# Attention scores from fp32 q and k, head group innermost, in place of three products of fp16 parts

**Profiler page.** One profiled execution on the slowest core, in us unless ns is written; L12 is line 12 of the kernel. 1 busy time (PEld: TensorE's weight loads), 2 busy tenths in 40 slices (PEclk: granted clock), 3 DMA queues, 4 the chain that ended last, 5 costly groups with the idle time before them and its releaser, 6 DMA issues. The chain is left out here.

```text
span 762.9 us, 28921 instructions
## 1 busy us (share of the span) xinstructions
PE 649.4 (85%) x11249; PEld 532.1 (70%) x11249; DVE 528.8 (69%) x1407; ACT 477.8 (63%) x974; POOL 363.7 (48%) x284
## 2 busy tenths in 40 slices
PE   0086889988898888878998759999999999999997
PEld 0065767776777677766777547777777777777775
DVE  2859768767888787878878755666666666666663
ACT  1165644764576546754576556777777777777774
POOL 2132323432243323432343206777777777777775
PEclk9996866767777767786668659999999999999999
DMA  8400000000000000000000010101010011110011
GB/s 258 137 22 9 18 16 0 14 14 14 0 14 14 14 0 14 14 14 14 0 14 15 4 44 1 28 28 27 27 27 27 27 27 27 27 27 27 27 29 41
DMA packets 22847, 21.06 MB, mean 28 GB/s; under 512 B 1328, under 2 KB 18000, under 8 KB 22688
## 3 DMA queue, kind: packets, MB, share of 16 engines
q1 hardware_dynamic: 22032, 18.76, 8.0%
q10 hardware_dynamic: 576, 1.51, 0.7%
q0 software_dynamic: 208, 0.36, 0.1%
HBM read 12.24 MB, written 4.19 MB: 22 GB/s over the span
## 5 line engine op out<-in xcount | busy, mean ns | idle before, releaser
L1024 POOL TENSOR_TENSOR hidden_lo<-hidden,hidden_hi 128x512 fp32r<-128x512 f32 x160 | 205.8, 1294 | 84.6 <-ACT hidden_hi L1159 82.0
L1270 DVE TENSOR_TENSOR hidden<-act_out,banks 128x512 f32<-128x512 f32 x128 | 87.6, 685 | 74.8 <-POOL hidden_lo L1024 62.8
L1053 PE MATMUL banks<-x_t,late_w_hi 128*128 128x512 f32 x352 | 114.0, 405 | 4.6 <-DVE x_t L1214 4.6
L1159 ACT CAST hidden_hi<-hidden 128x512 fp32r<-128x512 f32 x160 | 98.2, 614 | 12.5 <-DVE hidden L1270 12.2
L1151 ACT ACTIVATE act_out<-banks 128x512 f32<-128x512 f32 x128 | 75.7, 592 | 37.3 <-PE banks L1053 37.2
L899 POOL TENSOR_TENSOR scratch<-scratch 128x512 f32<-128x512 f32 x16 | 20.5, 1278 | 143.8 <-PE banks L538 142.4
L516 PE MATMUL banks<-q,k_heads 32*128 32x32 f16 x3072 | 81.1, 183 | 9.0 <-DVE scratch L764 7.8
L516 PEld LDWEIGHTS banks<-q,k_heads 32*128 32x128 f16 x3072 | 79.3, 99 | 10.0 <-issue 9.6
L655 ACT COPY vexp<-scratch 32x128 f32<-32x128 f32 x256 | 75.4, 295 | 2.8
L1053 PEld LDWEIGHTS banks<-x_t,late_w_hi 128*128 128x128 f32 x352 | 64.9, 192 | 16.9 <-DVE late_w_lo L1209 4.7
L907 POOL TENSOR_TENSOR ff_lo<-scratch,ff_hi 128x512 fp32r<-128x512 f32 x32 | 51.1, 1615 | 45.8 <-ACT ff_hi L622 45.8
(11 more groups left out here) (161 smaller groups left out, 1485.6 us busy)
## 6 DMA issues: line engine op xcount, KB each, us to landing
xn_all<-scratch SPq DMA_DIRECT2D x16, 256.0 KB, 2.3
c_rows<-x SPq DMA_DIRECT2D x16, 256.0 KB, 2.9
out<-c_rows SPq DMA_DIRECT2D x16, 256.0 KB, 2.4
rope<-t_rope ACTq DMA_DIRECT2D x1, 1024.0 KB, 12.8
late_raw<-w_up SPq DMA_DIRECT2D x1, 704.0 KB, 8.5
late_raw<-w_down SPq DMA_DIRECT2D x1, 640.0 KB, 5.6
router_raw<-t_router SPq DMA_DIRECT2D x1, 512.0 KB, 3.5
skip_all<-w_up ACTq DMA_DIRECT2D x1, 320.0 KB, 5.0
```

The source lines that it names most:

```text
L1024: nc.gpsimd.tensor_tensor(hidden_lo[k % 5], hidden[k % 2], hidden_hi[k % 5].bitcast(F32), ALU.subtract).then_inc(s_lo, 1)
L1053: last = nc.tensor.matmul(out, weights[a][:, block * P:(block + 1) * P], rhs[c], start=i == 0, stop=i == 2)
L1159: nc.scalar.copy(hidden_hi[k % 5], hidden[k % 2]).then_inc(s_hi, 1)
L1270: nc.vector.tensor_tensor(hidden[k % 2], act_out[m % 2], banks[:, B + m % 2, :], ALU.mult).then_inc(s_h, 1)
```

**Starting point.**

- median of 3 runs: 765.38 us (764.74 to 768.36)
- span of the profiled execution: 762.9 us
- busy share of the span: PE 85%, DVE 69%, ACT 63%, POOL 48%
- `attend_in` loop, one block (from one block's first matmul of L503 to the next): 24.08 us
- score matmuls, L516: 3072, busy 81.1 us
- masks of the scores, L777: 64, busy 44.0 us
- DVE instructions L293 to L301 ahead of the loop: 26.91 to 28.02 us
- first matmul of L420: 42.42 us

**Task.**

```python
q, k, v, ff = jnp.split(qkvff, [C, 2 * C, 3 * C], axis=-1)
q = xpos_apply(q, downscale=False)
k = xpos_apply(k, downscale=True)
...
scores = jnp.einsum('bhtd,bhsd->bhts', q, k) * hd ** (-0.5)
scores = scores * decay_mask(H, T)[None]
y = jnp.einsum('bhts,bhsd->bhtd', scores, v)
```

**Patch.** q and k stay fp32, and each score is one matmul instead of three; the loop over the four groups is now inside the loop over the 16 chunks, and all four groups are signalled in the last chunk. The fp16 tiles, their casts and subtractions, and the scaling of weights and tables are gone. `expand_k` reads `k_t` itself. `square_y` reads PSUM instead of `y_all`, and the next state updates wait for it.

```diff
-    q_16 = sb("q_16", [P, 2, T], F16)
-    k_16 = sb("k_16", [P, 2, T], F16)
-    k_heads = sb("k_heads", [P, 2, 4 * T], F16)
+    k_heads = sb("k_heads", [P, 4 * T])
...
             def wait_for_state_updates(b):
                 wait(pe, s_krow, b + 1)
                 wait(pe, s_vr, b + 1)
-                wait(pe, s_yk, b)
+                wait(pe, s_ysq, b)
...
             def scores(b):
                 wait(pe, s_kh, b + 1)
-                wait(pe, s_qp16, b + 1)
-                wait(pe, s_ql16, b + 1)
+                wait(pe, s_qt, b + 1)
                 wait(pe, s_um, b + 1)
-                for h in range(GROUPS):
-                    for n in range(CHUNKS):
-                        rows, cols = slice(32 * h, 32 * h + 32), slice(CHUNK * n, CHUNK * n + CHUNK)
-                        for i, (a, c) in enumerate(PARTS):
-                            last = nc.tensor.matmul(banks[:, h, cols], k_heads[rows, a, n * P:(n + 1) * P],
-                                                    q_16[rows, c, cols], start=i == 0, stop=i == 2)
-                    last.then_inc(s_sc, 1)
+                for n in range(CHUNKS):
+                    cols = slice(CHUNK * n, CHUNK * n + CHUNK)
+                    for h in range(GROUPS):
+                        rows = slice(32 * h, 32 * h + 32)
+                        last = nc.tensor.matmul(banks[:, h, cols], k_heads[rows, n * P:(n + 1) * P],
+                                                q_t[rows, cols], start=True, stop=True)
+                        if n == CHUNKS - 1:
+                            last.then_inc(s_sc, 1)
...
-            def high_part_k(b):
-                wait(act, s_kt, b + 1)
-                wait(act, s_kh, b)
-                nc.scalar.copy(k_16[:, 0, :], k_t).then_inc(s_kp16, 1)
-
-            def high_part_q(b):
-                wait(act, s_qt, b + 1)
-                wait(act, s_sc, 4 * b)
-                nc.scalar.copy(q_16[:, 0, :], q_t).then_inc(s_qp16, 1)
...
             def square_y(b):
-                nc.scalar.activation(y_sq, y_all[:, bass.ds(b * T, T)], ACT.Square).then_inc(s_ysq, 1)
+                nc.scalar.activation(y_sq.rearrange("p (j g e) -> p j g e", j=TILES, g=GROUPS),
+                                     banks[:, 0:4, 0:P].rearrange("p g (j e) -> p j g e", j=TILES),
+                                     ACT.Square).then_inc(s_ysq, 1)
...
             def expand_k(b):
-                wait(dve, s_kp16, b + 1)
-                wait(dve, s_kl16, b + 1)
+                wait(dve, s_kt, b + 1)
                 wait(dve, s_sc, 4 * b)
-                heads = k_heads[:, :, :].rearrange("p w (n h s) -> p (w n) h s", h=4, s=CHUNK)
-                k_chunks = k_16[:, :, :].rearrange("p w (n s) -> p (w n) s", s=CHUNK)
+                heads = k_heads[:, :].rearrange("p (n h s) -> p n h s", h=4, s=CHUNK)
+                k_chunks = k_t.rearrange("p (n s) -> p n s", s=CHUNK)
...
             def sum_k(b):
                 wait(pool, s_ks, b + 1)
                 wait(pool, s_ktr, b)
-                wait(pool, s_kl16, b)
+                wait(pool, s_kh, b)
                 nc.gpsimd.tensor_tensor(k_t, cosine, sine, ALU.add).then_inc(s_kt, 1)
-                wait(pool, s_kp16, b + 1)
-                wait(pool, s_kh, b)
-                nc.gpsimd.tensor_tensor(k_16[:, 1, :], k_t, k_16[:, 0, :], ALU.subtract).then_inc(s_kl16, 1)
...
                 nc.gpsimd.tensor_tensor(q_t, cosine, sine, ALU.add).then_inc(s_qt, 1)
-                wait(pool, s_qp16, b + 1)
-                wait(pool, s_sc, 4 * b)
-                nc.gpsimd.tensor_tensor(q_16[:, 1, :], q_t, q_16[:, 0, :], ALU.subtract).then_inc(s_ql16, 1)
```

More of the change, by code:

```diff
@@ L26 @@
 F32R = mybir.dt.float32r
-F16 = mybir.dt.float16
-I32 = mybir.dt.int32
 HEADS = 16
@@ L179, in build @@
         s_rms_fold = sem("rms_folded")
-        s_amax, s_amax_all = sem("largest_of_partition"), sem("largest_of_all")
         s_fold = sem("v_centred")
-        s_inverse, s_scaled = sem("scales_ready"), sem("q_k_scaled")
         s_hi = sem("high_parts")
         g.s_split = s_split = sem("weights_split")
-        s_tab_scaled = sem("tables_scaled")
         g.s_zero = s_zero = sem("vexp_zeroed")
@@ L198, in build @@
         v_mean = small[:, 7 * NT:7 * NT + HEADS]
-        spare = small[:, 7 * NT + HEADS:8 * NT]
-        amax, power, inverse, both = spare[:, 0:2], spare[:, 2:4], spare[:, 4:6], spare[:, 6:7]
-        amax_all, amin = spare[:, 8:10], spare[:, 10:12]
         with nc.Block() as block:
@@ L224, in _ @@
                                      scale=vec[:, 0:1]).then_inc(s_rms_fold, 1)
[L226 to L232, removed]
+                act.wait_ge(s_rms_fold, 1)
                 act.wait_ge(s_fold, 1)
@@ L246, in _ @@
                 nc.gpsimd.memset(vexp[:, :], 0.0).then_inc(s_zero, 1)
-                pool.wait_ge(s_amax, 1)
-                nc.gpsimd.partition_all_reduce(amax_all, amax, P, bass.bass_isa.ReduceOp.max).then_inc(s_amax_all, 1)
                 pool.wait_ge(s_hi, 1)
@@ L277, in _ @@
                 dve.wait_ge(s_rms_fold, 1)
[L278 to L282, removed]
                 v_w = early_raw[:, V * P:(V + 1) * P].rearrange("p (h d) -> p h d", d=HD)
@@ L289, in _ @@
                 statistics(2)
[L292 to L297, removed]
                 dve.wait_ge(s_ctab, 32)
-                dve.wait_ge(s_step, steps[0])
-                nc.vector.tensor_scalar(causal[:, :], causal[:, :], both, None, ALU.mult).then_inc(s_tab_scaled, 1)
-                nc.vector.tensor_scalar(state_mask[:, :], state_mask[:, :], both, None, ALU.mult).then_inc(s_tab_scaled, 1)
                 statistics(3)
@@ L321, in _ @@
                 step(nc.vector.reciprocal(row_rms[:, :], nrm))
-                dve.wait_ge(s_tab_scaled, 2)
         attend(nc, sem, g)
@@ L392, in attend_in @@
     s_kt = sem("a_k_t_ready")
-    s_kp16 = sem("a_k_high_part")
-    s_kl16 = sem("a_k_low_part")
     s_kh = sem("a_k_heads_ready")
@@ L399, in attend_in @@
     s_qt = sem("a_q_t_ready")
-    s_qp16 = sem("a_q_high_part")
-    s_ql16 = sem("a_q_low_part")
     s_vp = sem("a_v_projected")
@@ L679, in _ @@
             gate_scores(0)
-            high_part_k(0)
             norm_s(1)
@@ L684, in _ @@
             x_by_channels(1)
-            high_part_q(0)
             def body(b, last=False):
@@ L690, in body @@
                 gate_scores(b + 1)
-                high_part_k(b + 1)
                 if not last:
@@ L699, in body @@
                 wait_for_square(b, last)
-                high_part_q(b + 1)
                 square_y(b)
```

**Predicted.** VectorE's chain was taken to bound the block: +2.9 us per block, times 15 is 43 us, last block +1 us, start -3 us, sum 806 us. Predicted 804 us, 8 times in 10 between 768 and 836; slower 0.85.

**Outcome.** Change in run time: +4.8%.

| | before | after |
|---|---|---|
| median of 4 runs, us | 766.04 (764.74 to 768.36) | 802.79 (801.62 to 810.8) |
| ratio to before | | 1.0482, 95% interval 1.0416 to 1.0549 |
| span of the profiled execution, us | 762.9 | 799.8 |
| mean time of a block in `attend_in`, us | 24.88 | 27.72 |
| first matmul of the state updates, us from the start | 58.06 | 54.10 |

The kernel is slower by 4.8%. The time of a block is the distance between the first state-update matmuls of two blocks in the timeline, over 15 distances. The blocks of one execution are not alike: in the kernel before they take 20.8 to 27.8 us, and the block of 24.08 us is one of the shorter ones. The loop adds 15 x 2.83 = 42.5 us and the start gives back 4.0 us.

What follows compares the result with a forecast made beforehand.

Steps and rivals of the forecast that it cites:

- The chain: In the loop, VectorE runs nearly without a pause from first masks to keep_skip, so what delays it delays the block.
- The length of the stage: Score stage in the loop: 128 fp32 records, 6.1 us at half-clock, half that at full clock; 5.0 us taken, against 5.05 us.
- the four row groups run side by side: Score matmuls on TensorE: four row groups expected to overlap, so 0.19/4 us for each of 128 records.
- The rotation of k: On VectorE in each block: expected to start near 223.0 us, 3.1 us later, as all banks are done only at the end.
- expand_k: VectorE step of 1.67 us on the chain: half the elements in a wider type, so 0.2 us given back.
- the casts and subtractions: Casts on ScalarE and subtractions on GpSimd go, but nothing on the chain waits for them; no gain counted.
- the two that were too low: Block terms of the sum: rotation of k 3.1 us later, and expand_k giving back 0.2 us.
- The dropped steps ahead of it: Ahead of the loop: the lost steps were to return about 3 us.
- The last block: End of the loop: the last block was to add about 1 us.
- The strongest way to a faster kernel: Score stage: row groups overlap wholly at high clock, stage 1.5 us, each block loses 0.5 us, 754 us; faster 0.11.

**Why the prediction was right in sum, and where its terms were off.**

**The main cause.** The change makes the kernel slower because the four score banks are all signalled at the end of the stage, and VectorE, whose list closes the loop, has its two first masks ahead of everything else. From the start of the scores to the rotation of k a block takes 6.86 us instead of 3.29 us, 3.57 us more. The place of the signal alone makes 3.03 us of it; the rest goes with the stage, which takes 5.72 us on the mean of 15 blocks instead of 5.07 us. With only the signal moved to the end of the stage, fp16 products and old order kept, the kernel before took 819.38 us (ratio 1.066, interval 1.0591 to 1.073). With the rotation and the row norms put ahead of those masks, the changed kernel took 725.34 us instead of 802.79 us.

**The chain was read rightly.** The prediction said that VectorE runs nearly without a pause from the first mask to keep_skip (the addition that TensorE waits for ahead of k's transposes), so that a late bank delays the block. Both runs above confirm it: the signal alone put the rotation off by 3.03 us and made the block 3.75 us longer.

**The length of the stage: the size was off.** The prediction divided the 0.19 us of the gate's records by four row groups, which made 6.1 us at half clock, assumed a mixture of clocks, and took 5.0 us; the mean was 5.72 us. It took the gate's records for half-clock ones, but their stretch has a granted clock of 0.63. At a mean granted clock of 0.50 the stage takes 7.05 us, at one of 0.90 it takes 4.11 us; stages that begin at 1.00 and soon fall to 0.50 take up to 6.18 us. That the four row groups run side by side was right, though by a factor of 3.4 and not 4: with the group outermost a record takes 187 ns, interleaved 55 ns. The rotation of k came 3.57 us later, where 3.1 us was predicted. The Trainium skill, "TensorE: Matmul & The Clock Gate", section "The mechanism", says that a weight load overlaps running matmuls only when its row group differs; the two orders, 22.65 and at most 7.05 us, agree.

**expand_k: missed.** This step, in which VectorE spreads k over four copies, was given back 0.2 us for half the elements. It takes 1.67 us in both kernels: four instructions on 128x1024 fp16 before, four on 128x512 fp32 after.

**What stood in the sum as nothing, and was not.** Four terms were absent.

Ahead of the scores a block gains 0.82 us (3.69 to 2.87 us from state updates to scores). That nothing on the chain waits for the casts and subtractions overlooked that the gate waits for the gelu, which stands behind the cast of q on ScalarE. In the kernel before ScalarE first waits 0.58 us for GpSimd's q and then casts it, and the gate starts 1.03 us late; in most blocks of the kernel after the gate does not wait. With the rotation ahead of the masks in both kernels the same stretch takes 3.66 and 2.82 us, while the stretch ahead of it, from k's transposes to the state updates, is about as long in both (6.51 and 6.46 us).

```profile
235.55 0.62 ACT L637 CAST q<-scratch 128x512 f16<-128x512 f32 x1 [0.58 <-POOL scratch L899]
```

From rotation to k's transposes a block gains 0.72 us: GpSimd's subtraction for k is gone, which had run beside a small VectorE addition and stretched it by 0.65 us (below).

From k's transposes to the next block's state updates it loses 0.80 us, and this has two parts. The first is a wait of the change itself: TensorE now waits until ScalarE has squared y, and not only until y is kept, before it goes on with the second of the three projections ahead of the state updates. In these rows of the kernel after the square ends at 278.58 us, and TensorE's next matmul starts at 278.79 us, 0.69 us behind the one before it instead of 0.23 us.

```profile
277.98 0.60 ACT L619 ACTIVATE scratch<-banks 128x512 f32<-128x512 f32 x1
```

```profile
278.10 0.40 PE L381 MATMUL banks<-xs_t_hi,early_w_lo 128*128 128x512 f32 x1
278.79 0.47 PE L381 MATMUL banks<-xs_t_hi,early_w_hi 128*128 128x512 f32 x1 [0.29 <-issue]
```

In the kernel before the same two matmuls start 0.23 us apart.

```profile
235.11 0.40 PE L420 MATMUL banks<-xs_t_hi,early_w_lo 128*128 128x512 f32 x1
235.34 0.39 PE L420 MATMUL banks<-xs_t_hi,early_w_hi 128*128 128x512 f32 x1
```

With it the three projections take 2.79 us instead of 2.27 us, in 13 of the 15 blocks: about 0.45 us on the mean. The other 0.35 us goes with TensorE's clock: the granted clock from k's transposes to the next state updates falls from 0.81 to 0.74 on the mean of 14 blocks (the last does not have this work).

Together: +3.57 - 0.82 - 0.72 + 0.80 = +2.83 us in a block, where +3.1 - 0.2 = +2.9 us was predicted. The absent terms make -0.74 us, and the two that were too low make +0.67 us. So that the predicted 804 us lies 1.2 us from the measured 802.79 us is partly luck (the terms of the prediction added up to 806 us); an error of 0.5 us in a block would have been 7.5 us.

**Outside the loop.** The dropped steps ahead of it were put at 3 us and gave 4.0 us (the first state updates start at 54.10 us instead of 58.06 us). The last block was to add 1 us, and the part behind its first state update became 1.6 us shorter, not traced to a cause: 36.9 us of span less 42.5 us of loop and plus 4.0 us of start.

**The other side.** The strongest way to a faster kernel was named as full overlap at a high clock, with a stage of 1.5 us. It did not come for fp32. With fp16 products and the group innermost the stage did fall to 1.84 us, and the kernel before still took 779.26 us (ratio 1.0156, interval 1.009 to 1.0222). There VectorE's list was no shorter, TensorE waited 4.95 us, and the matmuls behind that wait ran at a granted clock of 0.50; 7.7 us more lie in three stages in the middle of which TensorE stood still. A short stage brought nothing by itself.

**What stays open.** The wait for the square, the cast of q ahead of the gelu and the clock behind the longer wait are read from the rows; none of them was tried by itself. The granted clock at the start of the scores differs from block to block (stages from 4.11 to 7.05 us), and what sets it there was not isolated.

**What to carry to other kernels.**

When a loop over independent outputs is turned inside out so that work on them overlaps, all of them finish together; look up who consumes the first one, and whether that engine has other work that it could do first. Here that reordering of one engine's list was worth 77 us in the changed kernel. In the kernel before it was worth 3.2% (743.84 us), and with it in both kernels the change, which alone lost 4.8%, gains 2.5%. Look also at every wait that an edit moves: the one for the square cost about 0.5 us in a block. And where an engine waits longer, price the stage behind the wait too: TensorE's clock was lower there.

**What the runs showed of the hardware.**

**Interleaving of row groups.** Matmuls of 32 contraction rows and 128 weight columns on four row groups, at a granted clock of 0.50: fp32 records take 187 ns each group by group (32 in 6.0 us) and 55 ns interleaved (128 in 7.03 us), a factor of 3.4; fp16 ones take 26 ns (192 in 5.05 us) and 9.6 ns (192 in 1.84 us), a factor of 2.7. An fp32 product is two records, 2 x 55 = 110 ns, and its three fp16 parts take 3 x 9.6 = 29 ns: the fp16 split is the cheaper of the two on TensorE once both are interleaved.

**A small VectorE addition four times as long beside GpSimd.** In the kernel before, a `tensor_tensor` on 128x48 elements, with both inputs in SBUF, took 0.84 us while GpSimd subtracted (0.80 to 0.85 us in 15 of the 16 blocks). It ended at 225.29 us, GpSimd at 225.22 us.

```profile
224.45 0.84 DVE L815 TENSOR_TENSOR pairs<-score 128x48 f32<-128x48 f32 x1
```

```profile
224.06 1.16 POOL L894 TENSOR_TENSOR k<-scratch,k 128x512 f16<-128x512 f32 x1 [0.73 <-ACT k L632]
```

In the kernel after, without the subtraction, the same addition takes 0.19 us (0.19 to 0.21 us in 15 of the 16 blocks).

```profile
266.52 0.19 DVE L763 TENSOR_TENSOR pairs<-score 128x48 f32<-128x48 f32 x1
```

The Trainium skill, "SBUF — State Buffer", section "SBUF: two separate sides", says that VectorE and GpSimd share a port pair under an exclusive lock, which a VectorE instruction with two SBUF inputs also needs against a GpSimd one that reads SBUF; these rows agree.

**The clock after a wait.** TensorE's wait ahead of k's transposes is 2.20 us in this block of the kernel before and 4.12 us in this one of the kernel after. The two stretches hold the same 146 matmuls, from the transposes to the next state updates; of the 2.0 us between them 0.5 us is the wait for the square.

```profile
230.86:236.84 5.98, 5.33 (x146) 4.16 (x146) 4.82 (x25) 3.43 (x7) 1.79 (x2) 1.00 0.11 44
```

```profile
217.95:225.95 8.00, 7.07 (x146) 5.39 (x146) 5.39 (x26) 4.49 (x7) 1.28 (x1) 0.78 0.08 33
```

Not all blocks of the kernel before are like this one. Over the first 2 us from the transposes on, the granted clock there is 1.00 in 7 of 15 blocks, 0.50 to 0.53 in 6 and between in 2, with waits of up to 2.33 us, and waits of 1.5 us stand in front of half clock as well. In the kernel after, in the fp16 kernel with its banks signalled together and in that with the groups innermost, TensorE waits 2.29 to 5.74 us, and it is 0.50 in all 45 blocks. In the changed kernel with the rotation ahead of the masks TensorE waits 0.94 us at most in 14 of 15 blocks, and it is 1.00 in these 14. In the kernel before with the same move it waits 1.36 us at most, and it is 1.00 in 8 blocks and 0.50 to 0.55 in 7. So the clock goes with the wait over these kernels, but the length of the wait alone does not settle it in a block.

The Trainium skill, "TensorE: Matmul & The Clock Gate", section "What's actually happening", names two levels of the clock, 1.2 and 2.4 GHz; 0.50 and 1.00 of the rows are these two.
